# Row maxima turned on DVE, one fold per head, and denominators shared half and half between POOL and ACT

**Profile.** How to read it: one execution, slowest core, us unless ns; L and a number is a source line. 1 busy time by engine, 2 the same in 40 slices (tenths; PEclk the granted TensorE clock), 3 DMA queues, 4 the chain that set the end, 5 groups by cost and what they waited for, 6 DMA issues and landing times.

```text
span 1173.8 us, 26474 instructions; the slowest of 8 cores (1167.9 to 1173.8 us)
## 1 busy us (share of the span) xinstructions
PE 1057.7 (90%) x9528; PEld 742.0 (63%) x9528; DVE 1017.1 (87%) x1597; ACT 913.0 (78%) x2051; POOL 1044.2 (89%) x864
## 2 busy tenths in 40 slices
PE   4787817599999999999999999999999999999997
PEld 3443402376677677677777776666677677777785
DVE  5999852689999999999999999899899989999992
ACT  3597847568878978888888887887878978888863
POOL 4598977989999999999999999999999999999931
PEclk9888858889999999999999999999999999999998
DMA  8454572100111111111012114111011111101002
GB/s 214 130 144 105 159 201 74 47 11 29 36 38 36 30 40 33 34 30 45 26 45 85 40 56 117 30 31 40 31 38 36 36 35 34 32 24 41 2 2 73
DMA packets 88759, 67.15 MB, mean 57 GB/s; under 512 B 54366, under 2 KB 77364, under 8 KB 88628
## 3 DMA queue, kind: packets, MB, share of 16 engines
q1 hardware_dynamic: 88628, 65.45, 20.1%
HBM read 45.89 MB, written 19.53 MB: 56 GB/s over the span
## 4 chain that ended last, share of the span: by engine, by line
PE 60%; POOL 12%; ACT 10%; DVE 10%; issue 7%; DMA 1%; SPq 0%; ACTq 0%; DVEq 0%; POOLq 0%
PE rotating_ps L984 17%; PE out_ps L1002 8%; PE rotating_ps L988 7%; PE rotating_ps L969 7%; PE second_ps L1544 5%; PE second_ps L1674 4%; ACT weights_T L1063 4%; PE second_ps L1633 3%; PE second_ps L1717 2%; PE second_ps L1651 2%; DVE inverse_ps L1109 2%; POOL values L331 2%; ACT weights L1047 1%; DVE weights L1135 1%; PE second_ps L1622 1%
## 5 line engine op out<-in xcount | busy, mean ns | idle before, releaser
L1063 ACT ACTIVATE weights_T<-rotating_ps 128x512 f32<-128x512 f32 x512 | 318.1, 623 | 82.2 <-PE rotating_ps L988 79.0
L1047 ACT ACTIVATE weights<-rotating_ps 128x512 f32<-128x512 f32 x512 | 315.9, 623 | 53.7 <-PE rotating_ps L969 53.4
L984 PE MATMUL rotating_ps<-ident,weights 128*128 128x128 f32 x2048 | 322.5, 280 | 11.7 <-ACT weights_T L1063 9.4
L1219 POOL TENSOR_TENSOR pair<-weights 128x1024 f32<-128x1024 f32 x128 | 302.9, 2367 | 0.9 <-issue 0.9
L984 PEld LDWEIGHTS rotating_ps<-ident,weights 128*128 128x128 f32 x2048 | 239.3, 143 | 96.3 <-ACT weights_T L1063 35.7
L1135 DVE CUSTOM_DVE_ANT_1 weights<-weights,inverse_ps,row_top 128x1024 f32<-128x1024 f32 x192 | 244.9, 1276 | 14.0
L1109 DVE RECIPROCAL inverse_ps<-oct 128x256 f32<-128x256 f32 x128 | 224.7, 1755 | 34.5 <-POOL oct L1231 34.5
L969 PE MATMUL rotating_ps<-k_stack,q_stack 128*128 128x512 bf16 x512 | 195.4, 385 | 4.6 <-ACT weights L1047 3.0
L1209 POOL TENSOR_SCALAR weights<-weights 128x1536 f32<-128x1536 f32 x128 | 188.8, 1475 | 10.8
L988 PE MATMUL rotating_ps<-top_row,minus_ones 128*128 128x512 bf16 x512 | 194.8, 380 | 0.0
L1125 DVE TENSOR_TENSOR inverse_ps<-inverse_ps,pair 128x512 f32<-128x512 f32 x256 | 172.3, 693 | 2.2
(11 more groups left out here) (224 smaller groups left out, 1692.0 us busy)
## 6 DMA issues: line engine op xcount, KB each, us to landing
k_stack<-scratch_kstack SPq DMA_DIRECT2D x128, 96.0 KB, 2.3
scratch_values<-values SPq DMA_DIRECT2D x16, 512.0 KB, 3.4
head_values<-scratch_values SPq DMA_DIRECT2D x16, 512.0 KB, 3.6
scratch_kstack<-part SPq DMA_DIRECT2D x48, 128.0 KB
x_tiles<-in_x SPq DMA_DIRECT2D x8, 512.0 KB, 9.7
k_stack<-scratch_kstack SPq DMA_DIRECT2D x64, 64.0 KB, 2.3
f_wqkv<-in_wqkv SPq DMA_DIRECT2D x4, 768.0 KB, 7.9
f_w<-in_w SPq DMA_DIRECT2D x4, 682.0 KB
```

The source lines that it names most:

```text
L984: pe.matmul(out[:, j * P:(j + 1) * P], score_piece(t, 8 * n + g)[:, j * P:(j + 1) * P], const["ident"][:, :], start=(j == 0), stop=False, ...
L1047: act.activation(score_piece(t, 8 * n + j), bank(("S", 8 * n + j))[:, :], ACT.Square).then_inc(s["emptied"], 1)
L1063: act.activation(pt[m % NPT][:, :], bank(("T", m))[:, :], ACT.Exp).then_inc(s["emptied"], 1)
L1219: pool.tensor_tensor(p2[k % NPROD][:, :], d[:, 0:Q2], d[:, Q2:HALF], ALU.mult).then_inc(s["pairs"], 1)
```

**Old kernel.**

| what | us |
|---|---|
| median of 3 executions | 1177.74 (1175.32 to 1194.61) |
| the profiled execution | 1175.48 |
| its span (slowest core) | 1173.8 |
| PE busy | 1057.7 (90%) |
| POOL busy | 1044.2 (89%) |
| DVE busy | 1017.1 (87%) |
| ACT busy | 913.0 (78%) |

**Reference program.**

```python
# x is 4096 x 256; 16 heads of 16. A second branch (two layers of local attention and MLP) is added to this one.
attn = jnp.einsum('bqhd,bkhd->bhqk', q, k)
sq = attn * attn
nsum = (qn + kn).transpose(0, 2, 1)[..., None]      # sums of squares of q and k
w = sq / (nsum - 2.0 * sq + EPS)
w = jax.nn.softmax(w, axis=-1)
out = jnp.einsum('bhqk,bkhd->bqhd', w, v).reshape(B, S, D)
return out @ wo + bo
```

**Change tried.** Three things change, and the lists of places with them. DVE spreads the two bfloat16 parts of each row maximum over columns 0 and 1 of every block of 32 and turns them with its own transpose, where PE turned them through a rotating bank and ACT copied them. The outputs of the four row tiles of a head are folded by four matmuls into one bank and kept by one copy, where each row tile had its own. ACT makes the denominators of two of the four pieces of a half row and POOL those of the other two (1024 columns), where they made one and three (1536 columns).

```diff
 SCORES = 20
-ROW, TURN, WEIGH = 11, 12, 14
+TURN, WEIGH = 12, 14
 TAKE_OUT, FOLD, SETTLED = 22, 23, 6
...
+def folds(st):
+
+    n = (st - FOLD) // 8
+    return n // NT if piece(st - FOLD) and (st - FOLD) % 8 == 0 and n % NT == NT - 1 else None
+
+
 def slot_table():
...
     for st in range(STEPS):
-        order += [("M", (st - ROW) // 8)] if piece(st - ROW) and (st - ROW) % 8 == 0 else []
         order += [("T", st - TURN)] if piece(st - TURN) else []
         order += [("S", st + SCORES)] if piece(st + SCORES) else []
-        order += [("F", (st - FOLD) // 8)] if piece(st - FOLD) and (st - FOLD) % 8 == 0 else []
+        order += [("F", folds(st))] if folds(st) is not None else []
     return {use: q for q, use in enumerate(order)}
...
     return {"mp": [sb(f"top_parts{i}", [P, P], BF16) for i in range(2)], "minus": sb("minus_ones", [P, P], BF16),
-            "ident16": sb("identity_bf16", [P, P], BF16), "fold": sb("fold", [P, VW])}
+            "ident16": sb("identity_bf16", [P, P], BF16), "fold": sb("fold", [P, VW]),
+            "block": sb("block_of_32", [P, P // VW])}
...
 def set_attend_constants(pool, const, t, s):
...
         pool.memset(parts[:, :], 0.0)
-    pool.memset(t["minus"][:, :], 0.0).then_inc(s["consts_set"], 1)
-    pool.wait_ge(s["consts_set"], 1)
-    pool.memset(t["minus"][0:2, :], -1.0).then_inc(s["consts_set"], 1)
+    pool.memset(t["minus"][:, :], -1.0).then_inc(s["consts_set"], 1)
+    block = t["block"][:, :]
+    pool.memset(block, 1.0).then_inc(s["blocks_set"], 1)
+    pool.wait_ge(s["blocks_set"], 1)
+    pool.affine_select(out=block, in_=block, compare_op=ALU.is_ge, fill=0.0, base=0,
+                       pattern=[[-VW, P // VW]], channel_multiplier=1).then_inc(s["blocks_set"], 1)
+    pool.wait_ge(s["blocks_set"], 2)
+    pool.affine_select(out=block, in_=block, compare_op=ALU.is_ge, fill=0.0, base=VW - 1,
+                       pattern=[[VW, P // VW]], channel_multiplier=-1).then_inc(s["blocks_set"], 1)
     pool.tensor_copy(t["ident16"][:, :], const["ident"][:, :]).then_inc(s["consts_set"], 1)
...
     for j in range(P // VW):
-        pool.wait_ge(s["consts_set"], j + 4)
+        pool.wait_ge(s["consts_set"], j + 3)
         pool.affine_select(out=fold[:, :], in_=fold[:, :], compare_op=ALU.not_equal, fill=1.0, base=-j * VW,
...
             "mrow": [sb(f"top_row{i}", [P, P], BF16) for i in range(2)],
-            "oT": [sb(f"out_T{i}", [P, P]) for i in range(2)],
+            "oT": sb("out_T", [P, NT + 1, P]),
             "rsum": sb("row_sum_inv", [P, NT, H]),
...
-ATTEND_SEMS = """k_loaded0 k_loaded1 v_loaded q_loaded0 q_loaded1 q_loaded2 q_loaded3 consts_set
+ATTEND_SEMS = """blocks_set top_rows k_loaded0 k_loaded1 v_loaded q_loaded0 q_loaded1 q_loaded2 q_loaded3 consts_set
     filled weighed emptied out_taken
...
-    def row_of_tops(n):
-
-        out = bank(("M", n))
-        if n == 0:
-            pe.wait_ge(s["consts_set"], 4 + P // VW)
-        pe.wait_ge(s["top_parts"], n + 1)
-        pe.matmul(out[:, 0:P], t["mp"][n % 2][:, :], t["ident16"][:, :], start=True, stop=True).then_inc(s["filled"], 1)
-
     def turn(n, g):
...
         out = bank(("T", 8 * n + g))
+        if g == 0:
+            pe.wait_ge(s["top"], 4 * n + 4)
         for j in range(4):
...
                       start=(j == 0), stop=False, is_transpose=True, skip_group_check=True)
+        if n == 0 and g == 0:
+            pe.wait_ge(s["consts_set"], 3 + P // VW)
         if g == 0:
-            pe.wait_ge(s["emptied"], SLOT["M", n] + 1)
+            pe.wait_ge(s["top_rows"], n + 1)
         pe.matmul(out[:, :].rearrange("p (j q) -> p j q", j=4), t["minus"][:, :],
...
-    def fold_out(n):
-
-        out = bank(("F", n))
-        pe.wait_ge(s["out_taken"], n + 1)
-        pe.matmul(out[:, 0:DH + 1], oT[n % 2][:, :], t["fold"][:, 0:DH + 1],
-                  start=True, stop=True).then_inc(s["filled"], 1)
+    def fold_out(h):
+
+        out = bank(("F", h))
+        pe.wait_ge(s["out_taken"], NT * (h + 1))
+        for i in range(NT):
+            mm = pe.matmul(out[:, i * (DH + 1):(i + 1) * (DH + 1)], oT[:, (h * NT + i) % (NT + 1), :], t["fold"][:, 0:DH + 1],
+                           start=True, stop=True)
+        mm.then_inc(s["filled"], 1)
...
     for st in range(-SCORES, STEPS):
-        if piece(st - ROW) and (st - ROW) % 8 == 0:
-            row_of_tops((st - ROW) // 8)
-            next(side)
         if piece(st - TURN):
...
                 next(side)
-        if piece(st - FOLD) and (st - FOLD) % 8 == 0:
-            fold_out((st - FOLD) // 8)
+        if folds(st) is not None:
+            fold_out(folds(st))
             next(side)
...
         act.activation(d, d, ACT.Copy, bias=POLE * SHRINK, scale=-1.5 * SHRINK).then_inc(s["last_denoms"], 1)
-
-    def copy_row(n):
-        act.activation(t["mrow"][n % 2][:, :], bank(("M", n))[:, 0:P], ACT.Copy).then_inc(s["emptied"], 1)
     def exponentials(n, g):
...
     def take_out(n):
         act.wait_ge(s["weighed"], 8 * n + 8)
-        act.activation(oT[n % 2][:, :], ops[:, 0:P], ACT.Copy).then_inc(s["out_taken"], 1)
-
-    def keep_out(n):
-        h, tile = divmod(n, NT)
-        act.activation(keep["heads"][:, tile, h, :], bank(("F", n))[:, 0:DH + 1], ACT.Copy).then_inc(s["emptied"], 1)
-
-    act.wait_ge(s["consts_set"], 4 + P // VW)
+        if n > NT:
+            act.wait_ge(s["filled"], SLOT["F", (n - NT - 1) // NT] + 1)
+        act.activation(oT[:, n % (NT + 1), :], ops[:, 0:P], ACT.Copy).then_inc(s["out_taken"], 1)
+
+    def keep_out(h):
+        act.activation(keep["heads"][:, :, h, :], bank(("F", h))[:, 0:NT * (DH + 1)].rearrange("p (t d) -> p t d", t=NT),
+                       ACT.Copy).then_inc(s["emptied"], 1)
+
+    act.wait_ge(s["consts_set"], 3 + P // VW)
     next(side)
     for st in range(-SCORES, STEPS):
-        if piece(st - ROW) and (st - ROW) % 8 == 0:
-            copy_row((st - ROW) // 8)
-            next(side)
         if piece(st - TURN):
...
             next(side)
-        if piece(st + SCORES - 1) and (st + SCORES) % 4 == 0:
+        if piece(st + SCORES - 1) and (st + SCORES - 1) % 4 >= 2:
             denominators(st + SCORES - 1)
             next(side)
-        if piece(st - FOLD) and (st - FOLD) % 8 == 0:
-            keep_out((st - FOLD) // 8)
+        if folds(st) is not None:
+            keep_out(folds(st))
             next(side)
...
     p2, p4, p8, inv, top = t["p2"], t["p4"], t["p8"], t["inv"], t["top"]
+
+    def parts_of(n):
+        return t["mp"][n % 2][:, :].rearrange("p (j c) -> p j c", c=VW)
     def invert(k):
...
     def split_high(n):
-        mp, high = t["mp"][n % 2], top[:, n % 4, 3:4]
         dve.wait_ge(s["top"], 4 * n + 4)
...
             dve.wait_ge(s["consts_set"], 1)
+            dve.wait_ge(s["blocks_set"], 3)
         if n >= 2:
-            dve.wait_ge(s["filled"], SLOT["M", n - 2] + 1)
-        dve.tensor_copy(mp[:, 0:1], high).then_inc(s["top_high"], 1)
+            dve.wait_ge(s["top_rows"], n - 1)
+        dve.tensor_scalar(parts_of(n)[:, :, 0], t["block"][:, :], top[:, n % 4, 3:4], None,
+                          ALU.mult).then_inc(s["top_high"], 1)
     def split_low(n):
-        mp, high = t["mp"][n % 2], top[:, n % 4, 3:4]
         dve.wait_ge(s["top_high"], n + 1)
-        dve.tensor_scalar(mp[:, 1:2], mp[:, 0:1], -1.0, high, ALU.mult, ALU.add).then_inc(s["top_parts"], 1)
+        dve.scalar_tensor_tensor(out=parts_of(n)[:, :, 1], in0=t["block"][:, :], scalar=top[:, n % 4, 3:4],
+                                 in1=parts_of(n)[:, :, 0], op0=ALU.mult, op1=ALU.subtract).then_inc(s["top_parts"], 1)
+
+    def turn_tops(n):
+
+        dve.wait_ge(s["top_parts"], n + 1)
+        if n >= 2:
+            dve.wait_ge(s["filled"], SLOT["T", 8 * (n - 2) + 7] + 1)
+        dve.transpose(out=t["mrow"][n % 2][:, :], in_=t["mp"][n % 2][:, :]).then_inc(s["top_rows"], 1)
     def normalise(i):
...
         heads, rsum = keep["heads"][:, :, h0:h1, 0:DH], t["rsum"][:, :, h0:h1]
-        dve.wait_ge(s["emptied"], SLOT["F", h1 * NT - 1] + 1)
+        dve.wait_ge(s["emptied"], SLOT["F", h1 - 1] + 1)
         dve.reciprocal(rsum, keep["heads"][:, :, h0:h1, DH]).then_inc(s["sums_inv"], 1)
...
             split_low(k // 2 - 1)
+            next(side)
+        if i == 1 and k % 2 == 0 and 0 <= k - 2 < 2 * N:
+            turn_tops(k // 2 - 1)
             next(side)
...
     def denominators(k):
...
         d = half_row(t, k)
-        pool.wait_ge(s["emptied"], SLOT["S", 4 * k + 2] + 1)
-        pool.tensor_scalar(d[:, 0:HALF - G], d[:, 0:HALF - G], -1.5 * SHRINK, POLE * SHRINK, ALU.mult,
+        pool.wait_ge(s["emptied"], SLOT["S", 4 * k + 1] + 1)
+        pool.tensor_scalar(d[:, 0:Q2], d[:, 0:Q2], -1.5 * SHRINK, POLE * SHRINK, ALU.mult,
                            ALU.add).then_inc(s["denoms"], 1)
...
     def pairs(k):
...
         pool.wait_ge(s["denoms"], k + 1)
-        pool.wait_ge(s["last_denoms"], k + 1)
+        pool.wait_ge(s["last_denoms"], 2 * k + 2)
```

(22 more changed lines are left out.)

**After the run.** New time over old: 1.0355, so slower.

The kernel became slower: 1218.06 us median (1217.57 to 1219.73), a ratio of 1.0355 to the kernel before, 95% interval 1.0331 to 1.038. The forecast was 1164 us. (Ratios here compare undisturbed executions only; a median can hold disturbed ones, so the ratio is the number to read.) The profiled execution took 1219.73 us, its slowest core's span is 1218.0 us.

A forecast was written before the change was run, and what follows sets the result against it. With POOL relieved, DVE and the PE-ACT loop were to set the rate between about 270 and 1110 us; 0.22 us off 14.7 us per tile, over 64 tiles, gave 14 us off: 1164 us, range 1146 to 1188.

The forecast's parts named there:

- by the 0.2 us small rows about 0.3 us: DVE, per row tile: a transpose and two slightly wider small operations add about 0.3 us, from 93% to 95% busy.
- POOL stops being a limit: Attention stretch: POOL falls from 97 to about 90% busy, 0.98 us off per row tile; DVE and PE-ACT loop set the rate.
- the 985 estimated by proportion from 1536 columns: POOL's denominators, twice per row tile: 1536 to 1024 columns, an estimated 1475 to 985 ns.
- the matmul that PE lost: PE, per row tile: one small matmul less, under 0.1 us.
- 95% of 14.7 us: DVE's bound per row tile: at 95% busy it would allow 14.7 down to about 14.1 us, 4%.
- The gain expected from POOL's relief and PE's saved hand-overs, 14 us: Attention stretch: PE's hand-overs yield 0.2 to 0.3 us per tile, ACT takes part back; 0.22 us over 64 tiles.
- The named way to the slower side: Strongest contrary case: a third of ACT's 0.85 us per tile falls on PE's bank waits, 18 us added; slower-by-over-2% chance 0.12.
- ACT's added 0.85 us per tile: ACT, per row tile: second denominators pieces 2 x 0.65 us, minus row copy 0.30 and output copies about 0.15 us.

**Why the prediction was wrong.**

The forecast was 1164 us, 14 us less than before; the kernel became 3.55% slower, 1218 us.

**The main cause: two tiny DVE operations that wait for POOL.** The change makes the two bfloat16 parts of each row maximum with operations of four columns that multiply a small mask (ones and zeros, one column per block of 32) and read only SBUF, where the kernel before used a cast and an operation of one column. Between 600 and 1100 us their means were 937 and 817 ns, against 151 and 205 ns. They took 0.23 us when POOL was idle. Of the 128, 95 took longer, and each of those ended 0.02 to 0.05 us behind the POOL instruction that was running; the longest took 2.41 us, beside a POOL pair product of 2.36. DVE was 93% busy and had little room for it: it rose to 97% (both between 900 and 1000 us), and a row tile took about 500 us / (259/8) = 15.4 us instead of 500 / (273/8) = 14.7 (eight exponentials per tile, 259 and 273 of them in 500 us). With the mask that both read placed in PSUM, and all other parts of the change kept, every one of the 128 operations took 224 to 239 ns and the kernel took 1178.73 us, ratio 1.0 (0.9976 to 1.0023) to the kernel before. With the two operations alone put into the kernel before it took 1232.02 us, ratio 1.0458. So the waits account for the whole slowdown: without them the rest of the change comes out even, and by themselves they cost more than the whole change did. The granted clock followed them, a mean of 0.99 with the waits and 1.00 with the mask in PSUM, from 270 to 1100 us.

This agrees with the Trainium skill, page "SBUF — State Buffer", section "Who interferes with whom": DVE and GpSimd share one pair of SBUF ports as an exclusive lock, held for the whole instruction, which a DVE instruction takes when it has two SBUF inputs (against a GpSimd instruction that reads SBUF) or runs in a two-port mode, and tensor_scalar is among those that can. The page "VectorE: DVE Perf Modes", section "Mode 2×_2P — use both read ports for one tensor", says that this mode needs SBUF, as PSUM has only one read port for DVE. Moving the mask to PSUM left the first operation without an SBUF tensor to read and the second with one, and ended the waits, as it would by these rules. One case differs from the lock of the first page: beside POOL's powers (x to the power -1/2, 2.93 us at 128x16), which read and write SBUF, these operations took 0.23 us, and here the measurement decides.

**The step that failed: "by the 0.2 us small rows about 0.3 us" for DVE's added work.** It took the duration of a one-column operation for a four-column one because both are small. The term was 1.69 us per tile, more than five times the forecast. The transpose alone took 0.296 us and never waited, so it used up the whole 0.3. What failed was the pair of operations that prepare it, for which no wait for POOL was put in. Even without the waits, with the mask in PSUM, they took 0.235 us each against 0.151 and 0.205, so that DVE's added work was 0.235 + 0.235 + 0.301 - 0.151 - 0.205 = 0.42 us. The cost in the changed kernel lay in reading the mask from SBUF. The operations of one column had read SBUF too and had not waited; no run separates what spared them.

**"POOL stops being a limit."** This held: POOL fell from 97% to 84% busy. That is lower than the 90% expected, since POOL now stood waiting, 38.7 us of 500 ahead of its pair products; without DVE's waits it was at 88%. The piece of 1024 columns took 1046 ns, not the 985 estimated by proportion from 1536 columns. Two smaller terms were off as well: the matmul that PE lost had taken 0.22 us, not under 0.1, and 95% of 14.7 us is 14.0 us of DVE work, not 14.1. Neither bears on the outcome.

**The gain expected from POOL's relief and PE's saved hand-overs, 14 us, was not seen either.** Without the waits the change gave nothing: 1178.73 us. That kernel also makes the copy of the mask, though, 64 times 0.154 us or an estimated 10 us of DVE at most, so a gain of up to that size is not excluded. In it the share of ACT's denominators is neutral: giving the piece back to POOL made it 1179.57 us, ratio 1.0018 (1.0004 to 1.0032). In the kernel before the shift alone costs 1.5%: 1196.28 us, ratio 1.0151. There POOL had slack that nobody used, while PE stayed 97% busy. A fully busy POOL was thus not proof that POOL alone held the time; PE, POOL and DVE were within a few per cent of each other, and relief of one meets the next.

**The named way to the slower side was the wrong one.** It was ACT's added 0.85 us per tile falling on PE's waits, 1196 us. The shift to ACT alone, in the kernel before, did cost that much. It is partly luck that the sizes agree, as the term took a third of 0.85 us and the run added two pieces of 0.665 us per tile. But it was not what made this kernel slow: with ACT's share restored and the rest of the change kept, the kernel was still at ratio 1.0398 (1.0353 to 1.0443).

**What stays open.** The fold of a head and the new places of the second branch were not run by themselves, so how much they give is not known, nor what gives back about 1% while the waits are there (1.0458 for the two operations alone, 1.0355 for the whole change). Why ACT's second piece costs 1.5% in the kernel before and nothing in the changed one is not shown either. One row points to an answer: between 600 and 1100 us that piece raised the wait of PE's weight loads for ACT from 68.4 to 81.2 us, 8.4 us of it behind the small copy of each row tile's folded output, where there had been 0.2. The changed kernel makes one such copy per head, and with the mask in PSUM that wait was 0.2 us again. No run tests this.

**What to carry to other kernels.**

Before a small DVE operation is moved or widened beside a busy POOL, ask where its inputs lie. Here an operation of four columns with two tensors in SBUF, or with its only source and its output there, cost its own duration plus, most often, the rest of the POOL instruction it met; one of one column and the transpose did not. Allow for that wait in the sum, and look in the trace for a spread between shortest and longest. A source in PSUM took the wait away, at the price of a 0.154 us copy. And where three engines are all over 90% busy, price every microsecond added to any of them before counting relief of another as gain.

**What the runs showed of the hardware that was not expected.**

- The same DVE operation of 128x4 took 218 to 2414 ns with its source in SBUF and 234 to 239 ns with its source in PSUM, although it writes only four elements per partition. The one-column operations of the kernel before did not spread: the cast took 146 to 156 ns and the other 165 to 216 ns, though 54 of the 64 of each ran wholly within a POOL instruction.
- Not every POOL instruction holds them. Six of the eight that did not wait in the changed kernel stood beside a POOL power. In the kernel before with the two operations alone, the second of them (from 928.10 us) took 0.23 us inside a POOL power of 128x16 that ran from 927.62 to 930.55 us:

```profile
928.10 0.23 DVE L1164 SCALAR_TENSOR_TENSOR top_parts<-block_of,row_top,top_parts 128x4 bf16<-128x4 f32 x1
```

```profile
927.62 2.93 POOL L2132 TENSOR_TENSOR f_rinv<-f_ssq,f_minus_half 128x16 f32<-128x16 f32 x1
```

- The waits are all on DVE's side in duration: POOL's pair product took 2367 ns in the kernel before and in the kernel after.
- DVE's own transpose of 128x128 bfloat16, from SBUF to SBUF, did not spread: 292 to 311 ns over its 64 occurrences in the kernel after, 51 of them wholly within a POOL instruction (one at 614.84 us, within POOL's quad product of 614.38 to 615.66 us).
